# Layer 0's first sweep in a new order, and the degrees sent through memory instead of eight matmuls with ones

**Trace summary.** One profiled execution on the slowest core, in us unless ns is written; L12 is line 12 of the kernel. 1 busy time (PEld: TensorE's weight loads), 2 busy tenths in 40 slices (PEclk: granted clock), 3 DMA queues, 4 the chain that ended last, 5 costly groups with the idle time before them and its releaser, 6 DMA issues.

```text
span 1259.8 us, 8811 instructions
## 1 busy us (share of the span) xinstructions
PE 1190.9 (95%) x3100; PEld 556.2 (44%) x3100; DVE 750.7 (60%) x822; ACT 617.5 (49%) x437; POOL 145.1 (12%) x92
## 2 busy tenths in 40 slices
PE   2789999999799999999999999999999999999998
PEld 1434444444344444444445444444444444444444
DVE  7789766112685765666647567777467666741123
ACT  2113000000788887797765778887527485810000
POOL 2464222010330000000001000000110000000000
PEclk9899999999799999999999999999999999999999
DMA  9999887887289779486699545554765755648871
GB/s 364 422 366 366 335 319 276 293 305 268 95 304 398 301 296 346 159 316 253 275 390 367 209 158 180 187 193 174 277 228 229 300 209 225 218 171 303 305 272 33
DMA packets 51226, 336.51 MB, mean 267 GB/s; under 512 B 5610, under 2 KB 10480, under 8 KB 10608
## 3 DMA queue, kind: packets, MB, share of 16 engines
q1 hardware_dynamic: 41616, 303.06, 64.0%
q10 hardware_dynamic: 9568, 32.91, 6.5%
HBM read 303.44 MB, written 32.51 MB: 267 GB/s over the span
## 4 chain that ended last, share of the span: by engine, by line
PE 83%; DVE 6%; issue 4%; POOL 3%; ACT 2%; DMA 2%; SPq 0%; DVEq 0%; ACTq 0%; POOLq 0%
PE main L1080 52%; PE chain L1080 27%; PE small L1087 2%; DMA tiles<-in_adj_dram 2%; DVE weights L1018 1%; DVE recips L1020 1%; POOL d L683 1%; PE small L1110 1%; DVE weights L1025 1%; POOL ln_rstd L673 1%; DVE recips L896 1%; POOL operand_b L689 1%; ACT recips L795 1%; PE small L1094 1%; ACT recips L796 1%
## 5 line engine op out<-in xcount | busy, mean ns | idle before, releaser
L1080 PE MATMUL main<-tiles,operand_b 128*128 128x512 f32 x792 | 348.2, 594 | 1.1 <-POOL operand_b L689 1.1
L1080 PE MATMUL chain<-tiles,operand_b 128*128 128x512 f32 x688 | 315.7, 605 | 16.6 <-POOL operand_b L689 16.6
L1080 PE MATMUL main<-tiles,operand_a 128*128 128x512 f32 x512 | 227.6, 597 | 3.5 <-issue 3.5
L1080 PEld LDWEIGHTS main<-tiles,operand_b 128*128 128x128 f32 x792 | 148.8, 191 | 178.9 <-issue 178.9
L1080 PEld LDWEIGHTS chain<-tiles,operand_b 128*128 128x128 f32 x688 | 132.5, 194 | 183.3 <-issue 183.3
L1018 DVE TENSOR_TENSOR weights<-tiles,recips 128x2048 f32<-128x2048 f32 x64 | 147.0, 2297 | 89.9 <-ACT recips L796 73.1
L1025 DVE SCALAR_TENSOR_TENSOR weights<-tiles,recips 128x2048 f32<-128x2048 f32 x64 | 148.0, 2313 | 72.5 <-ACT recips L805 72.5
L804 ACT ACTIVATE recips<-recips,radial 128x2048 f32<-128x2048 f32 x64 | 127.9, 1999 | 80.3 <-DVE recips L1020 75.7
L1080 PEld LDWEIGHTS main<-tiles,operand_a 128*128 128x128 f32 x512 | 97.1, 192 | 121.5 <-issue 121.5
L1020 DVE SCALAR_TENSOR_TENSOR recips<-weights,recips 128x2048 f32<-128x2048 f32 x64 | 146.7, 2292 | 2.2
L795 ACT ACTIVATE recips<-tiles,tiny 128x2048 f32<-128x2048 f32 x64 | 127.6, 1993 | 34.3 <-DVE weights L1025 33.4
(11 more groups left out here) (102 smaller groups left out, 583.0 us busy)
## 6 DMA issues: line engine op xcount, KB each, us to landing
tiles<-in_adj_dram SPq DMA_DIRECT2D x249, 1024.0 KB, 5.6
kept_weights<-weights ACTq DMA_DIRECT2D x29, 1024.0 KB, 7.6
weights<-kept_weights SPq DMA_DIRECT2D x29, 1024.0 KB, 4.8
weights<-in_adj_dram SPq DMA_DIRECT2D x9, 1024.0 KB, 6.5
out_dram<-scratch ACTq DMA_DIRECT2D x8, 256.0 KB, 2.3
x<-in_x_dram SPq DMA_DIRECT2D x1, 1536.0 KB, 24.1
x<-in_x_dram SPq DMA_DIRECT2D x1, 512.0 KB, 5.1
w_sb<-in_L_gnn_W_dram ACTq DMA_DIRECT2D x3, 64.0 KB
```

The source lines that it names most:

```text
L1080: last = nc.tensor.matmul(bank[:, :], operand_of[s.layer][:, B * s.j + b, :], moving[:, b, :], start=s.first and b == 0, stop=s.last and b ...
```

**Timings so far.**

- time, median of 3: 1258.23 us (1257.52 to 1261.98)
- the profiled execution's own time: 1261.74 us
- its span in the trace: 1259.8 us
- TensorE (PE) busy: 1190.9 us, 95% of the span
- VectorE (DVE) busy: 750.7 us, 60%
- ScalarE (ACT) busy: 617.5 us, 49%
- GpSimd (POOL) busy: 145.1 us, 12%
- tile loads: 249 of 1024 KB
- the fold of row 0 begins at: 31.98 us
- row adds of VectorE, 128x2048 (L896): 2.38 us each for 44 of them

**Computes.**

```python
h = jnp.maximum(_layernorm(x, axis=-1), 0.0)
rowsum = adj.sum(axis=1)
d_inv_sqrt = jax.lax.rsqrt(rowsum + 1e-06)
adj_norm = adj * d_inv_sqrt[:, None] * d_inv_sqrt[None, :]
support = h @ W + b
out = adj_norm @ support
# batch norm over the nodes, gamma, beta, relu
x = x + out
# layer 1: x + silu((adj @ silu((adj @ h) @ W + b)) @ W + b)
# layer 2: x + S @ (h @ W + B), S a radial function of adj, zero on the diagonal
# layer 3: x + normalized(adj + I) @ (h @ W) + b
```

**Change tried.**

- The steps of the first sweep are laid down row by row by a function of their own (`first_sweep`), no longer by start times per panel. While row i is loaded, its product with column 0, the diagonal product of row i - 1, the early product and the other products of row i are spread over the eight tiles; the layer norm, transpose and support of panel i + 1 have fixed places in row i. Row 1 begins with tile (1, 0). The last product (7, 7) moves behind (0, 4) of the second sweep.
- The last tile of each of the rows 0 to 2 is loaded in two halves, the accumulator is halved after the seventh tile, and the last tile is added to it in halves (each 128x1024). x is loaded in four parts instead of two.
- The folds write one bank of the second sweep (`ROW_SUMS_BANK`) instead of the small banks. ScalarE, not VectorE, reads the sums, and ScalarE, not GpSimd, scales the support, a block of 128 at a time; a product's matmul waits for its own block.
- The bias of layer 0 is added by GpSimd from a row on every partition. Before, VectorE split it into three bf16 parts and TensorE added it by a matmul.
- The degrees are transposed once, stored to memory (16 KB) and read back by every partition (2 MB), in place of the diagonal matrices of GpSimd and the eight matmuls with ones.
- The layer norm's statistics have eight slots instead of two.

```diff
+ROW_SUMS_BANK = ("main", 1)
...
-SUPPORTS_AT = (0, 0, 11, 12, 25, 34, 39, 46)
-BIAS_PARTS = 3
+LAST_ROW_AFTER = (L0, 0, 4)
+HALVED_VISITS = (NP - 1, 2 * NP - 1, 3 * NP - 1)
+X_PAIR_BEHIND_VISIT = {NP - 1: 1, 2 * NP - 1: 2, 4 * NP - 1: 3}
+FIRST_ROW = ("norm 0 norm 1", "scale 0 transpose 0", "scale 1 support 0", "transpose 1 support 1", "", "", "", "")
+INPUT_ORDERS = {0: ("norm",), 4: ("scale", "transpose"), 5: ("support",)}
+LN_SLOTS = 8
 
 
...
 
 
 STAGES = {
-    IN: [(0, "norm"), (1, "scale"), (3, "transpose"), (4, "support")],
-    "degree": [(0, "fold"), (5, "degree_row")],
+    IN: [(0, "norm"), (0, "scale"), (0, "transpose"), (0, "support")],
     "batch_norm": [(0, "bn_apply"), (2, "untranspose"), (2, "norm"), (3, "scale")],
     L1A: [(2, "dense")],
...
-    rows = [(i, j, False, j <= i or early_layer0(i, j)) for i in up for j in fresh_last(i, range(NP - 1, i, -1)) + [i]]
+    rows = [(i, j, False, j <= i or early_layer0(i, j)) for i in up
+            for j in ([0] if i == 1 else []) + fresh_last(i, range(NP - 1, i, -1))[:7 if i != 1 else 6] + [i]]
     l0 = [(i, j, True, False) for i in up for j in range(i + 1, NP) if not early_layer0(i, j)]
 
...
-        elif what == "fold":
-            self.made["fold", i] = self.small("fold", i=i, support=self.made["support", i],
-                                              diag_free=self.made.get(("degree_row", i - 1), -1) + 1).e
-            made_by = ("pool", i)
-        elif what == "degree_row":
-            panel.e = self.small("degree_row", i=i).e
-            self.made["degree_row", i] = panel.e
         if (layer, what) in MAKES:
             of, time = MAKES[layer, what]
             self.made_by[of, i] = made_by
...
         return panel
+
+    def first_sweep(self, rows):
+
+        inputs = [Step("panel", layer=IN, i=i, stages=list(STAGES[IN])) for i in range(NP)]
+        visit_of = {}
+
+        def run(orders):
+            words = orders.split()
+            while words:
+                what, i = words.pop(0), int(words.pop(0))
+                if what == "product":
+                    j = int(words.pop(0))
+                    self.product(visit_of[i, j], L0, i, j, "chain")
+                else:
+                    assert inputs[i].stages[0][1] == what, (what, i)
+                    self.stage(inputs[i])
+
+        for i in range(NP):
+            if i == 0:
+                orders = FIRST_ROW
+            else:
+                todo = [f"product {i} 0", f"product {i - 1} {i - 1}"][::1 if i > 1 else -1]
+                todo += [f"product {i - 2} {i - 1}"] if i >= 2 and early_layer0(i - 2, i - 1) else []
+                todo += [f"product {i} {j}" for j in range(1, i)]
+                orders, given = [], 0
+                for n in range(NP):
+                    upto = -(-(n + 1) * len(todo) // NP) if n < NP - 1 else len(todo)
+                    upto = upto if n >= NP - 2 else min(upto, len(todo) - 1)
+                    inputs_now = [f"{what} {i + 1}" for what in INPUT_ORDERS.get(n, ()) if i + 1 < NP]
+                    orders.append(" ".join(todo[given:upto] + inputs_now))
+                    given = upto
+            for n, (_, j, _, _) in enumerate(rows[NP * i:NP * i + NP]):
+                v = len(self.visits)
+                self.visits.append(Step("visit", i=i, j=j))
+                visit_of[i, j] = v
+                s = self.emit("row_add", visit=v, i=i, n=n, last=n == NP - 1)
+                s.before = self.row_visit if n else None
+                self.row_visit = v
+                self.row_adds += n > 0
+                s.adds = self.row_adds
+                if n == NP - 1:
+                    self.emit("fold", i=i)
+                    self.emit("degrees", i=i)
+                    self.made_by[L0, i] = ("scaled", i)
+                run(orders[n])
+        self.last_row = visit_of[NP - 1, NP - 1]
...
             if (layer, i) == (L0, NP - 1):
-                self.take_until(self.made, ("degree_row", i))
-
-                self.emit("layer0_evacuate", i=i, chain_count=n + 1, e=self.made["degree_row", i])
+                self.emit("degree_rows_load")
+
+                self.emit("layer0_evacuate", i=i, chain_count=n + 1)
         elif layer == L0:
-            self.take_until(self.made, ("degree_row", i))
-            self.emit("layer0_evacuate", i=i, bank=g.bank, k=k, chain_count=self.made["partial", layer, i],
-                      e=self.made["degree_row", i])
+            self.emit("layer0_evacuate", i=i, bank=g.bank, k=k, chain_count=self.made["partial", layer, i])
...
             if chain == L0:
-                for i in range(NP):
-
-                    self.begin(IN, i, SUPPORTS_AT[i])
+                self.first_sweep(tiles)
+                continue
...
+                if (main, i, j) == LAST_ROW_AFTER:
+                    self.small("degree_rows")
+                    self.product(self.last_row, L0, NP - 1, NP - 1, "chain")
...
+            def load_x(pair):
+                pair_blocks = slice(2 * B * pair, 2 * B * pair + 2 * B)
+                sp.dma_start(x[:, pair_blocks, :], x_in[:, pair_blocks, :]).then_inc(x_loaded[pair], 16)
+
+            load_x(0)
             for s in steps:
                 if s.kind == "load":
                     v = visits[s.visit]
-                    if s.visit == X_REST_AT:
-                        sp.dma_start(x[:, 2 * B:NBLK, :], x_in[:, 2 * B:NBLK, :]).then_inc(x_loaded[1], 16)
                     if v.before is not None:
 
                         old = visits[v.before]
...
                             sp.wait_ge(rows_added, old.added)
                         if old.radial:
                             sp.wait_ge(weights_masked, old.radial)
-                    sp.dma_start(tile_of(s.visit), adj_in[v.i, v.j, :, :, :]).then_inc(tile_loaded[v.slot], 16)
+                    if s.visit in HALVED_VISITS:
+                        halves = [(slice(0, 2), tile_loaded[v.slot]), (slice(2, 4), second_half_loaded[s.visit])]
+                    else:
+                        halves = [(slice(0, 4), tile_loaded[v.slot])]
+                    for part, loaded in halves:
+                        sp.dma_start(tile_of(s.visit)[:, part, :], adj_in[v.i, v.j, :, part, :]).then_inc(loaded, 16)
+                    if s.visit in X_PAIR_BEHIND_VISIT:
+                        load_x(X_PAIR_BEHIND_VISIT[s.visit])
                 elif s.kind == "radial_load":
 
                     sp.wait_ge(weights_stored[s.stored[0]], 16 * s.stored[1])
...
+            pool.wait_ge(first_consts_loaded, 32)
             for s in steps:
-                if s.kind == "norm":
-                    h = s.norm % 2
+                if s.kind == "support" and s.layer == IN:
+
+                    wait_taken(pool, s.e)
+                    support = support0[:, B * s.i:B * s.i + B, :]
+                    nc.gpsimd.tensor_tensor(support, support, bias_rows[:, 2, :].unsqueeze(1).broadcast_to([P, B, P]), ALU.add)\
+                        .then_inc(support0_biased, 1)
...
                             .then_inc(shift_ready, 1)
-                elif s.kind == "fold":
+                elif s.kind == "degrees":
                     blocks = slice(B * s.i, B * s.i + B)
 
-                    wait_taken(pool, s.e)
+                    pool.wait_ge(sums_read, s.i + 1)
                     nc.gpsimd.tensor_tensor(d0[:, blocks], deg_in[:, blocks], minus_half[:, 0:B], ALU.pow)\
                         .then_inc(degree_ready, 1)
-                    pool.wait_ge(degree_ready, s.i + 1)
-
-                    wait_taken(pool, s.support)
-                    d = d0[:, blocks].unsqueeze(2).broadcast_to([P, B, P])
-                    nc.gpsimd.tensor_tensor(operand_of[L0][:, blocks, :], support0[:, blocks, :], d, ALU.mult)\
-                        .then_inc(operand0_ready, 1)
-                    if s.i:
-
-                        pool.wait_ge(small_done, s.diag_free)
-                    nc.gpsimd.tensor_tensor(diag[:, :, :], ident[:, :].unsqueeze(1).broadcast_to([P, B, P]), d,
-                                            ALU.mult).then_inc(diag_ready, 1)
                 elif s.kind == "layer3_degrees":
                     pool.wait_ge(degree3_in_ready, 1)
...
-                elif s.kind == "degree_row":
-                    nc.scalar.activation(degree_rows[:, s.i, :], small[s.bank][:, :], ACT.Copy)\
+                elif s.kind == "degrees":
+
+                    act.wait_ge(folds_done, s.i + 1)
+                    nc.scalar.activation(deg_in[:, blocks], row_sums[:, blocks], ACT.Copy, bias=DEG_EPS)
+                    nc.scalar.activation(row_sum[:, blocks], row_sums[:, blocks], ACT.Copy).then_inc(sums_read, 1)
+                    act.wait_ge(support0_biased, s.i + 1)
+                    act.wait_ge(degree_ready, s.i + 1)
+                    for n in range(B * s.i, B * s.i + B):
+                        nc.scalar.activation(operand_of[L0][:, n, :], support0[:, n, :], ACT.Copy, scale=d0[:, n:n + 1])\
```

(122 more changed lines are left out.)

52 lines of the change are left out of this document (13 added, 39 removed).

**Effect.** The edit saved 1.5% of the run time.

The kernel takes 1239.95 us, median of 4 (1238.86 to 1241.86), against 1258.09 us, ratio 0.9851 with a 95% interval of 0.9828 to 0.9874. That is 1.5% shorter and clear of the spread of the runs; by a bar of 2% for "faster" it counts as "same", to which the prediction gave a chance of 0.05. The profiled execution took 1239.67 us, its span is 1237.9 us against 1259.8 us.

A forecast was written before the change was run, and what follows sets the result against it. It took early rows as held above their 19.9 us of loads and TensorE as setting the pace from about the fifth row; gains of 15, 7 and 6 us made 28, less some 3 for stalls: 1233 us, range 1222 to 1245.

The forecast's parts named there:

- same: Outcome of the whole kernel's time: same was given a chance of 0.05, faster 0.92, slower 0.03.
- early rows: Layer 0's first rows: new order and halved last adds bring rows near 21 us apart, row 3's fold 15 us earlier.
- The stretch: The change acts in layer 0, which ends near 313 us; later layers stay as they are.
- The first fold near 30 us: Row 0 of layer 0: the first fold comes near 30 us, about 2 us earlier.
- The waits for the scaled support behind the first product: TensorE in layer 0: of about 10 us of waits some 3 are left, so 7 us gained.
- The lowered clock: Slower case, chance 0.03: TensorE stands at late degrees, 4 us a row more and a lowered clock, ending near 1268 us.
- The ones matmuls: TensorE in layer 0: they took 8.2 us for sixteen records; about 6 us of that lie behind row 3 and go.
- The sum: All gains in layer 0: 28 us, less some 3 us for remaining stalls, giving 1233 us.
- remaining stalls: Deduction from the summed gains of 28 us: some 3 us.

**Why the prediction was right in direction and size, and wrong about the cause of the early rows.**

The prediction was 1233 us, range 1222 to 1245; 1239.95 was measured. The main cause of the gain: three pieces of work were taken off engines that go through their steps in order. The reading of each row's sums went from VectorE to ScalarE, the scaling of the support from GpSimd to ScalarE, and the spreading of the degrees from TensorE and GpSimd to memory. With all three put back, and all else of the change kept, the kernel took 1254.96 us: 15.0 of the 18.1 us were gone. The rest of the change (the new order, the halved loads, the bias on GpSimd) keeps the other 3.0. That split is one of undoing in the new order. Whether the three moves would gain as much in the old order was not tried.

That the time fell into the range was partly luck: the largest term of the sum, 15 us, was put down to the new order and the halved adds, and what the runs show behind the early rows is the reading of the sums with the work that follows it, which the prediction did not price.

- **The stretch: the gain lies in layer 0, and later layers stay as they are.** Held: layer 0 ends at 290.4 instead of 313.4 us, and the later layers took 947.5 us against 946.4.
- **The early rows: 21 us apart by the new order and the halved last adds, 15 us gained at the fold of row 3.** Wrong in its cause, and too large. The spacing came to 21.8 us (25.3 before) and the fold 9.6 us earlier. The step that failed is the one that put this down to the order and the halves: with both in place but the three moves undone, the fold of row 3 stood at 108.0 us, where it was before the change (107.9). The new bias add on GpSimd is in that run too; cut short in the changed kernel, it let this fold come 1.9 us earlier, so the order and the halves may be worth about that much here, which no run separates. What held the rows apart with the three undone was VectorE. It adds a row, waits until TensorE has folded it (5.1 us for rows 0 to 2 together), reads the sums, and only then goes on; and GpSimd, started by the same reading, multiplies beside VectorE's layer norm, two short operations of which took 1.06 and 0.96 us a row instead of 0.17 each (another 5.1 us for three rows). TensorE was not what held these folds back. Before the change it was in part: VectorE waited 2.0, 3.7 and 3.3 us for the folds of rows 0 to 2, and ahead of those of rows 1 and 2 TensorE had waited 5.9 and 2.4 us for the scaled support and 2.7 and 2.3 us for the output of the layer norm. Putting only the reading back on VectorE cost 4.3 us at row 3; GpSimd's scaling cost 0.5 us there alone and 2.2 on top of it.
- **The first fold near 30 us.** Wrong: 33.0, later than the 32.0 of before. From 22 us on VectorE, not the loads, was last. GpSimd's two new bias adds (128x512) drew out VectorE's adds beside them, two of which took 6.15 us where two take 4.6; with the bias add cut to four elements a partition every such add took 2.29 us again and the fold came at 31.9. The Trainium skill says in "SBUF — State Buffer", section "Who interferes with whom", that a VectorE instruction with two SBUF inputs contends with a GpSimd instruction that reads SBUF, as an exclusive lock; the longest add, 3.16 us, is 0.87 us over the plain one, which agrees in kind. The other 1.9 us are the halved adds, which gained next to nothing: even with the bias add cut short VectorE waited for neither half of row 0's last tile, as 1.2 us of halving the accumulator went in ahead of them, and the halved form took 4.4 us in all where the whole one took 4.2.
- **The waits for the scaled support behind the first product: 10 us down to 3, by ScalarE's scaling block by block and an early place for product (i, 0).** The gain came and was larger: these waits fell from 10.7 us to 0.7. From the fold of row 3 on, where TensorE sets the pace, they fell from 8.3 us to 0.8 (the main products' 1.1 among the 8.3). The means were only partly those named. With GpSimd scaling whole panels again and nothing else, layer 0 ended 2.8 us later in the traced execution (the median rose by 5.5), and with all three moves undone the waits behind row 3 were still only 2.4 us. The new order puts a layer norm on VectorE right behind the sums, and beside it GpSimd's power and scaling took 2.1 us; before, beside VectorE's adds, they took 5.4. In the one row without a layer norm the old wait of 2.4 us was back. So the new order alone takes most of these waits away; whether ScalarE's scaling alone would do so in the old order was not tried.
- **The lowered clock.** Not priced for the likely case: the same 184 matmuls behind row 3 took 85.2 us before and 82.2 after, as the granted clock from 160 to 200 us rose from 0.91 to 1.00. Before, sixteen records took 8.8 us behind the wait of 2.4 us in row 5 (granted clock 0.61 from 166 to 170 us) and again in row 6; in row 4, behind a wait as long, they took 7.1 at a clock of 1.00.
- **The ones matmuls, 6 us behind row 3.** Held nearly: 5.1 us of them lay there. With them back, layer 0 ended 5.4 us later and the time was 4.5 us longer. TensorE sets the pace behind row 3, so their 0.86 us a row count in full. VectorE stands 48.4 us until the 2 MB are read back (37.6 at the same place with the matmuls back and no read), and TensorE does not wait for it.
- **The sum.** Of the forecast 25 us the traces show 21.9 and the medians 18.1. In the traces 9.6 us came up to the fold of row 3 instead of 15 (the first fold is 3.0 us later than forecast, the spacing takes the other 2.4), 13.4 from there to the end of layer 0 where waits, ones matmuls and remaining stalls had been put at 10, and the later layers took 1.1 longer. The other 3.7 us are in the base: the profiled execution before took 1261.74 us, 3.7 over the median from which the sum was subtracted, and the one after sits on its median.

**What to carry to other kernels.**

Where two engines wait for each other once per row, look in the waits of each for the small operation that closes the loop. Here it was two copies of 128x4, 0.3 us of work a row, for which VectorE waited 9.0 us in the first three rows. In this kernel moving this and two other pieces of work to where there was room was worth 15.0 us, and the rest of the change 3.0. Single undos understated the three (13.1 us added up, 15.0 together), as work put back on GpSimd drew out VectorE's layer norm only when VectorE also read the sums: undo parts together as well as singly before naming what paid, and look in the trace for what grew. And when a sum is taken from a trace, set it against that execution's own time, not against a median a few us away.

**What the runs showed of the hardware that was not expected.**

- GpSimd's power on 128x4 elements took 1.01 us beside VectorE's layer norm and 3.03 us beside VectorE's adds of two operands in SBUF; its 128x512 multiply took 1.07 and 2.35 us.
- Beside the layer norm it was VectorE that paid: two of its 128x4 operations, 0.17 us each where GpSimd did not multiply beside them, took 1.06 and 0.96 us beside two of these multiplies.
- An add of 128x2048 on VectorE that takes 2.29 us took up to 3.16 us beside GpSimd's add of 128x512. An add of 128x4 on GpSimd left every such VectorE add of the first 110 us at 2.29 us, but itself took 0.20 to 1.95 us.
